# Three transformer layers on one core: first MLP products, router and q, k, v as two float32 products in place of four of rounded operands

## The chip, the cores and the metric

The kernel runs on one core of a Trainium2 chip. A core has five engines with a queue of their own each: TensorE (PE in the profile; its weight loads are listed apart as PEld), VectorE (DVE), ScalarE (ACT), GpSimd (POOL) and SyncE (SP), which here only issues DMAs. The metric is the device time of one execution in microseconds (us), lower is better.

## The reference, cut to what matters

32 sequences of 128 tokens with 144 channels go through three conditioned transformer layers, and then through a rotation. What the change touches are the two products that follow each layer norm: q, k, v, and the first product of the MLP (with four experts and a router in the middle layer).

```python
h = _modulate(_layernorm(x), shift_msa, scale_msa)
qkv = h @ W_qkv + b_qkv                       # 144 -> 432
...
h = _modulate(_layernorm(x), shift_mlp, scale_mlp)
mlp = gelu(h @ W_fc1 + b_fc1) @ W_fc2 + b_fc2 # 144 -> 576 -> 144
...                                           # middle layer:
gate_logits = xf @ w_gate                     # 144 -> 4, top 2 of them
hmid = gelu(einsum('tc,ech->eth', xf, w1) + b1[:, None, :])
```

## The kernel before, in words

The token rows x stay in SBUF (X). Each layer l = 0, 1, 2 has an attention part and an MLP part, and the order of the instructions on each engine is written out by hand.

**Attention.** It runs over `pair(i)`, two sequences at a time (32 sequences, so 16 pairs a layer). DVE normalises a sequence into xh, TensorE turns it (line 1546 for the 128 first channels, 1547 for the rest) and ACT applies scale and shift while it copies the turned rows out of PSUM (`h_modulate`, lines 1198 and 1200). Then comes q, k, v: `qkv_product(P, s)`, two for each pair, 432 output columns each. After it ACT copies q, k and v out, DVE makes low parts of q and k (line 579), TensorE turns them, the scores are computed twice (line 1589 for the row maxima that DVE reduces in line 584, line 1596 for the exponentials), then values, turning back and the projection (lines 1613 to 1645). In the issue order of TensorE the products of pair i+1 stand inside pair i: the first after the second block of scores, the second near the end.

**MLP.** It runs over groups of four sequences (512 tokens), eight a layer. `first(m, par, e)` makes 128 hidden features at a time, with the weights standing still and the 512 tokens moving: 5 tiles a group in layers 0 and 2, 18 in layer 1, that is 8 x (5 + 18 + 5) = 224 tiles, and the router is one more product of four rows a group in layer 1. Each tile goes to one of two PSUM banks (PSA), ACT takes the GELU of it (line 1385), and `second` (line 1833) multiplies by the second weight, in plain float32. In layers 0 and 2 one tile of the first product alternates with one sequence of the second.

**The product.** 144 channels and a row for the bias are 145 rows, more than the 128 of the array. The kernel before splits both operands into a rounded high part and a low rest, in the format float32r (called fp32r in DVE's and ACT's rows; in the rows of TensorE both formats read f32): high weights by high h, low weights by high h, high weights by low h on the first 128 rows, and one product in which the same three pairings of the last 17 rows are stacked into 51 rows. So `split_product` (line 1532) issues four products. The pieces are made by ACT (`h_high`, lines 1212 and 1213: roundings hhi and hshi; `mlp_cast` and `qkv_cast`, the weights) and DVE (`low_parts`, lines 551 and 552: hlo and the stacked h3; `mlp_split`, `qkv_split`). `mlp_cast` and `mlp_split` are spread over eight pairs of each attention.

**Other names.** `keep_warm` issues products of 128 x 256 in plain float32 that nobody reads (line 1512). `skew_products` (lines 1504 and 1506) is a set of plain float32 products with 512 columns on 32 rows of the output, four beside each other. SP loads the weights: `load_raw` puts them into BIG, the last rows three times.

Of the kernel before, what the change touches and what calls it, by code (L numbers as in the profile page):

```python
# [5 lines left out]
F32 = mybir.dt.float32  # L6
# [53 lines left out]
def program(nc, d, out, gates_dram, skew_dram):  # L60
    ctx = ExitStack()
    with ctx:
# [20 lines left out]
        Ahi, Alo = sb("Ahi", [C0, WC], F32R), sb("Alo", [C0, WC], F32R)  # L83
        AW3 = sb("AW3", [128, WC], F32R)
        Mhi, Mlo = sb("Mhi", [C0, WMX], F32R), sb("Mlo", [C0, WMX], F32R)
        MW3 = sb("MW3", [128, WMX], F32R)
# [5 lines left out]
        hf = sb("hf", [128, MT * 128])  # L92
        hs = sb("hs", [S3, MT * 128])
        hshi = sb("hshi", [S3, MT * 128], F32R)
        hhi, hlo = sb("hhi", [128, 2, MT * 128], F32R), sb("hlo", [128, 2, MT * 128], F32R)
        h3 = sb("h3", [128, 2, MT * 128], F32R)
# [30 lines left out]
        def raw(n):  # L127
            return BIG[:, RAW0:RAW0 + n], BIG[0:S3, RAW0 + n:RAW0 + 2 * n]
# [49 lines left out]
        a_cast, a_split = sem("qkv_weights_cast"), sem("qkv_weights_split")  # L178
        m_cast, m_split = sem("mlp_weights_cast"), sem("mlp_weights_split")
# [7 lines left out]
        hf_ready, hhi_ready, h_ready = sem("hf_ready"), sem("hhi_ready"), sem("h_ready")  # L187
        qkv_ps, qk_hi, qk_lo, v_ev, va_set = (sem("qkv_product"), sem("qk_high"), sem("qk_low"), sem("v_ready"), sem("va_set"))
        h3_set, va_zero = sem("h3_set"), sem("values_cleared")
# [89 lines left out]
        def _(sp):  # L279
# [12 lines left out]
            def load_raw(name, n, s):  # L292

                wr, wr3 = raw(n)
                sp.dma_start(wr, d[name][0:C0, :]).then_inc(s, 16)
                for k in range(3):
                    load_rows(sp, wr3[k * C1:(k + 1) * C1, :], d[name], s)
# [23 lines left out]
            for l in range(LAYERS):  # L321
                sp.wait_ge(a_split, 2 * l + 2)
                sp.wait_ge(s_cps, LAYERS)
                load_raw(f"wm{l}", WM[l], ld_wm)
                wait(sp, f2_done, n_unit(l) * MT)
                nt = EXPERTS[l] * FT
# [35 lines left out]
                sp.wait_ge(m_split, 8 * (l + 1))  # L362
# [54 lines left out]
        def _(dve):  # L417
# [3 lines left out]
            V.memset(AW3[:, :].bitcast(F32), 0.0)  # L421
# [57 lines left out]
            def qkv_split(l):  # L479

                wr, wr3 = raw(WQKV)
                dve.wait_ge(a_cast, 2 * l + 2)
                (qk, v), (qk3, v3) = compact(wr, C0), compact(wr3, S3)
                hi, lo, w3 = (t[:, 0:2 * C].rearrange("p (h w) -> p h w", w=HD) for t in (Ahi, Alo, AW3))
                V.tensor_tensor(lo, qk, hi.bitcast(F32), ALU.subtract)
                V.tensor_tensor(Alo[:, 2 * C:WC], v, Ahi[:, 2 * C:WC].bitcast(F32), ALU.subtract).then_inc(a_split, 1)
                m = K[0:S3, K_MW:K_MW + 1]
                V.scalar_tensor_tensor(w3[0:S3], w3[0:S3].bitcast(F32), m, qk3, ALU.mult, ALU.add)
                V.scalar_tensor_tensor(AW3[0:S3, 2 * C:WC], AW3[0:S3, 2 * C:WC].bitcast(F32), m, v3, ALU.mult, ALU.add)\
                    .then_inc(a_split, 1)  # L490

            def mlp_split(l, n8):

                q, n = n8 // 2, WM[l]
                wr, wr3 = raw(n)
                at = slice(q * n // 4, (q + 1) * n // 4)
                dve.wait_ge(m_cast, 8 * l + n8 + 1)
                if n8 % 2 == 0:
                    V.tensor_tensor(Mlo[:, at], wr[:, at], Mhi[:, at].bitcast(F32), ALU.subtract).then_inc(m_split, 1)
                else:  # L500
# [64 lines left out]

            def attention(l):

                def h_second(P):

                    dve.wait_ge(hhi_ready, n_h(l, 0) + P + 1)  # L570
                    n0 = 256 * (P == NP + 1)
# [1671 lines left out]
```

## Time and profile before

| | us |
|---|---|
| median of 3 runs | 1229.36 |
| lowest and highest run | 1226.72, 1230.02 |
| the profiled execution | 1227.06 |
| its span, first to last instruction | 1225.3 |
| PE busy | 1170.6 |
| DVE busy | 928.8 |
| ACT busy | 790.2 |

The profiled execution lies 2.3 us below the median; between its span and its time are 1.8 us. The granted clock of TensorE is 0.994 over the span, so 2.4 GHz practically throughout. A row of TensorE gives the start and the modelled end of a product, and the ends of neighbours overlap; what a product costs a full engine is the distance from its start to the start of the next, and that is how the rows are used below.

### The profile page before, as it was taken

What the parts mean: (1) busy time and instruction counts of PE and PEld (TensorE: products, weight loads), DVE (VectorE), ACT (ScalarE), POOL (GpSimd) and SP (SyncE); (2) the same over time, 40 slices, a digit from 0 to 9 for tenths busy, and PEclk for the clock granted to TensorE, in tenths of its full rate; (3) what the DMA queues carried; (4) which work ended last, traced back from release to release, by engine and by line L of the source; (5) the groups of instructions that cost most, each with busy time, mean ns of one, the idle gap of its engine ahead of it and who ended that gap; (6) DMA issues with size and microseconds to landing.
All of it is one profiled execution on the core that took longest, in us unless ns stands there. A gap on an engine that the chain in (4) does not pass through costs nothing.

```text
span 1225.3 us, 35514 instructions
## 1 busy us (share of the span) xinstructions
PE 1170.6 (96%) x12864; PEld 937.8 (77%) x12864; DVE 928.8 (76%) x2503; ACT 790.2 (64%) x1809; POOL 746.5 (61%) x2055
## 2 busy tenths in 40 slices
PE   5999999999999999999999999999989999999997
PEld 3677777788767777778887888888857777777886
DVE  6899999776579999976558565656599999977432
ACT  3598989766489999873332432342468988875551
POOL 5566566566656656656657666666788888882000
PEclk8999999999999999999999999999999999999999
DMA  6311212333361122132211201111221111100121
GB/s 177 65 16 17 23 17 21 47 95 34 60 130 16 20 18 21 15 50 37 31 7 32 32 6 31 32 15 22 73 50 32 37 31 34 33 21 15 26 49 50
DMA packets 59409, 47.11 MB, mean 38 GB/s; under 512 B 9223, under 2 KB 54842, under 8 KB 58805
## 3 DMA queue, kind: packets, MB, share of 16 engines
q1 hardware_dynamic: 54972, 34.18, 12.2%
q0 software_dynamic: 3488, 8.52, 9.6%
q8 instruction: 105, 1.72, 0.6%
q10 hardware_dynamic: 780, 2.17, 0.5%
q14 instruction: 64, 0.52, 0.1%
HBM read 38.06 MB, written 3.10 MB: 34 GB/s over the span
## 4 chain that ended last, share of the span: by engine, by line
PE 81%; DVE 13%; issue 4%; ACT 2%; DMA 0%; SPq 0%; DVEq 0%; ACTq 0%
PE PSA L1532 16%; PE PS L1833 16%; PE PSA L1589 7%; PE PS L1613 7%; PE PS L1574 6%; PE PS L1532 5%; DVE BIG L584 4%; PE PSB L1801 2%; PE PS L1644 2%; PE PS L1634 2%; PE PS L1512 2%; PE PS L1645 1%; PE PS L1639 1%; PE PS L1850 1%; PE PSB L1596 1%
## 5 line engine op out<-in xcount | busy, mean ns | idle before, releaser
L1385 ACT ACTIVATE BIG<-PSA 128x512 f32<-128x512 f32 (+1 forms) x224 | 132.5, 595 | 247.4 <-PE PSA L1532 247.3
L584 DVE TENSOR_REDUCE BIG<-PSA 128x8 f32<-128x1024 f32 x192 | 234.2, 1220 | 24.0 <-PE PSA L1589 22.5
L1833 PE MATMUL PS<-w,BIG 128*128 128x144 f32 (+1 forms) x1664 | 223.2, 287 | 1.1 <-DVE BIG L870 1.0
L1833 PEld LDWEIGHTS PS<-w,BIG 128*128 128x128 f32 (+1 forms) x1664 | 213.6, 190 | 8.5 <-DVE BIG L870 1.9
L1250 ACT ACTIVATE BIG<-PSB 128x1024 f32<-128x1024 f32 x192 | 195.9, 1020 | 22.7 <-PE PSB L1596 22.6
L1589 PEld LDWEIGHTS PSA<-KK,Q 32*128 32x128 f32 x1536 | 103.1, 185 | 58.2 <-issue 40.8
L1589 PE MATMUL PSA<-KK,Q 32*128 32x128 f32 x1536 | 127.5, 281 | 17.2 <-DVE BIG L584 7.0
L2079 POOL MEMSET qrows<- 128x2 f32 x63 | 6.1, 97 | 208.4 <-DMA VB<-qrows 208.4
L1596 PE MATMUL PSB<-Q,KK 32*128 32x128 f32 x1536 | 127.5, 283 | 0.0
L1574 PE MATMUL PS<-K,qt 128*128 128x128 f32 x768 | 121.6, 283 | 4.1 <-DVE qt L579 2.7
L1613 PE MATMUL PS<-BIG,VA 128*32 128x128 f32 x3072 | 123.7, 279 | 0.0
L1574 PEld LDWEIGHTS PS<-K,qt 128*128 128x128 f32 x768 | 87.6, 142 | 27.1 <-DVE qt L579 15.6
L1532 PE MATMUL PSA<-hhi,Mhi 128*128 128x512 f32 (+1 forms) x224 | 100.0, 446 | 1.5 <-ACT BIG L1385 1.0
L1596 PEld LDWEIGHTS PSB<-Q,KK 32*128 32x128 f32 x1536 | 100.6, 185 | 1.1 <-DVE Q L592 0.6
L2064 POOL TENSOR_TENSOR QU<-qtree 128x72 f32<-128x72 f32 (+5 forms) x288 | 84.4, 293 | 22.6
L1613 PEld LDWEIGHTS PS<-BIG,VA 128*32 128x32 f32 x3072 | 72.2, 109 | 27.0 <-issue 19.7
L1532 PE MATMUL PSA<-hhi,Mlo 128*128 128x512 f32 (+1 forms) x224 | 88.6, 396 | 0.0
L1532 PE MATMUL PSA<-h,MW 128*128 128x512 f32 (+1 forms) x224 | 88.5, 395 | 0.0
L1532 PE MATMUL PSA<-hlo,Mhi 128*128 128x512 f32 (+1 forms) x224 | 88.0, 393 | 0.0
L2064 POOL TENSOR_TENSOR qtree<-QU 128x36 f32<-128x36 f32 (+5 forms) x288 | 72.5, 252 | 22.5
L870 DVE SCALAR_TENSOR_TENSOR BIG<-PS,BIG 128x144 f32<-128x144 f32 x96 | 35.0, 366 | 55.7 <-PE PS L1833 55.6
L592 DVE TENSOR_TENSOR Q<-Q,PS 128x512 fp32r<-128x512 f32 x96 | 65.6, 683 | 7.2 <-PE PS L1624 3.7
(330 smaller groups left out, 3053.2 us busy)
## 6 DMA issues: line engine op xcount, KB each, us to landing
gate<-gates SPq DMA_DIRECT2D x96, 72.0 KB, 2.9
mgate<-gates SPq DMA_DIRECT2D x96, 72.0 KB, 2.8
VB<-skew POOLq DMA_DIRECT2D x16, 288.0 KB, 3.7
Q<-skew SPq DMA_DIRECT2D x32, 128.0 KB, 3.0
X<-in_x SPq DMA_DIRECT2D x4, 576.0 KB, 9.7
out<-X SPq DMA_DIRECT2D x8, 288.0 KB, 3.6
BIG<-in_skew_w SPq DMA_DIRECT2D x2, 1024.0 KB
BIG<-in_wqkv SPq DMA_DIRECT2D x2, 584.0 KB
```

The lines of the kernel that those rows point to most:

```text
L584: V.tensor_reduce(nmax.rearrange("p (s w) -> p s w", w=HP)[:, 2 * a:2 * a + 2, 3 * HD:3 * HD + G], PSA[:, :].rearrange("p (r g k) -> p r g ...
L592: V.tensor_tensor(q, q.bitcast(F32), PS[5][:, 0:128].rearrange("p (o n) -> p o n", o=1).broadcast_to([128, G, 128]), ALU.add).then_inc(mro ...
L870: V.scalar_tensor_tensor(a, ps, cw[:, s * NE + e:s * NE + e + 1], a, ALU.mult, ALU.add).then_inc(acc_done, 1)
L1250: S.activation(PT[:, u % 2, a, :], PSB[:, :], ACT.Exp, scale=float(HD) ** -0.5).then_inc(exp_done, 1)
L1385: S.activation(hm[0:rows, slot, :], PS[(par * FTOT[l] + j) % 2][0:rows, :], gelu).then_inc(gelu_done, 1)
L1532: last = mm(o, a, b, start=(k == 0), stop=(k == 3))
L1574: last = nc.tensor.transpose(turn_bank(pn, j)[:, g * 128:(g + 1) * 128], qt[:, s, j % 2, 4 * g:4 * g + 4, :].rearrange("p h w -> p (h w)") ...
L1589: one = mm(PS[r][:, g * 128:(g + 1) * 128], Q[rows, par, g, q0:q0 + 128], KK[rows, par, g, q0:q0 + 128], start=True, stop=True)
L1596: two = mm(PS[2 + r][:, g * 128:(g + 1) * 128], KK[rows, par, g, q0:q0 + 128], Q[rows, par, g, q0:q0 + 128], start=True, stop=True)
L1613: last = mm(PS[6][p0:p0 + HP, at:at + 128], VA[:, u, G * g + 2 * a + r, :], PT[:, u % 2, a, (G * r + g) * 128:(G * r + g + 1) * 128], star ...
L1833: last = mm(o, hm[0:rows, slot, s * 128:(s + 1) * 128], w2[0:rows, w0 + k, :], start=(k == 0), stop=(k == tiles - 1))
L2064: link(R.tensor_tensor(t, a[:, :, 0:size], a[:, :, size:2 * size], ALU.add))
```

## The change

Both operands are kept as plain float32, in two pieces: the first 128 rows (weights A0w and M0w, tokens h0) and the rest, filled up with zeros to 128 rows (A1w, M1w, h1). Each product is two matmuls in place of four. The roundings (`h_high`, `mlp_cast_h`), the low parts (`low_parts`, `h_second`) and the splits of the weights (`mlp_cast`, `mlp_split`, `qkv_split`) are gone; ACT's scale and shift writes h0 and h1 itself. What is left of the work on weights is a compacting copy for q, k, v (`qkv_compact`, ACT). The MLP weights are loaded straight into M0w and M1w, which is issued after the last layer's second products are done (f2_done), and the last rows are loaded once and not three times. Semaphores of the removed steps go, and h_ready now counts ACT's scale and shift.

```diff
-            def split_product(o, weights, w, par, n0, n, weights_moving=False):
-
-                high, low, stacked = weights
-                pairs = ((high[:, w], hhi[:, par, n0:n0 + n]), (low[:, w], hhi[:, par, n0:n0 + n]),
-                         (high[:, w], hlo[:, par, n0:n0 + n]), (stacked[:, w], h3[:, par, n0:n0 + n]))
-                for k, (a, b) in enumerate(pairs):
-                    if weights_moving:
-                        a, b = b, a
-                    last = mm(o, a, b, start=(k == 0), stop=(k == 3))
-                return last
+            def weights_product(o, weights, w, par):
+
+                for k, (a, b) in enumerate(zip(weights, (h0, h1))):
+                    last = mm(o, a[:, w], b[:, par, :], start=(k == 0), stop=(k == 1))
+                return last
...
-                    split_product(qkv_bank(pn, s)[:, 0:WC], (Ahi, Alo, AW3), slice(0, WC), P % 2, s * 128, 128,
-                                  weights_moving=True).then_inc(qkv_ps, 1)
+                    tokens = slice(s * 128, (s + 1) * 128)
+                    mm(qkv_bank(pn, s)[:, 0:WC], h0[:, P % 2, tokens], A0w[:, :], start=True, stop=False)
+                    mm(qkv_bank(pn, s)[:, 0:WC], h1[:, P % 2, tokens], A1w[:, :], start=False, stop=True).then_inc(qkv_ps, 1)
...
-            def low_parts(par, n0, n1):
-                V.tensor_tensor(hlo[:, par, n0:n1], hf[:, n0:n1], hhi[:, par, n0:n1].bitcast(F32), ALU.subtract)
-                V.scalar_tensor_tensor(h3[0:S3, par, n0:n1], hshi[:, n0:n1].bitcast(F32), K[0:S3, K_MH:K_MH + 1], hs[:, n0:n1],
-                                       ALU.mult, ALU.add).then_inc(h_ready, 1)
...
-                    S.activation(hhi[:, 0 if P >= NP else P % 2, n0:n0 + 256], hf[:, n0:n0 + 256], ACT.Copy)
-                    S.activation(hshi[:, n0:n0 + 256], hs[:, n0:n0 + 256], ACT.Copy).then_inc(hhi_ready, 1)
...
-                load_raw(f"wm{l}", WM[l], ld_wm)
+                sp.wait_ge(s_const, 3)
                 wait(sp, f2_done, n_unit(l) * MT)
+                sp.dma_start(M0w[:, 0:WM[l]], d[f"wm{l}"][0:C0, :]).then_inc(ld_wm, 16)
+                load_rows(sp, M1w[0:C1, 0:WM[l]], d[f"wm{l}"], ld_wm)
```

In the MLP of layer 0 this is a stretch of TensorE's issue order before (PSA are the two banks of the first product, w the second weights, BIG the hidden features):

```order
L1532 MATMUL PSA<-hhi,Mhi 128x512
L1532 MATMUL PSA<-hhi,Mlo 128x512
L1532 MATMUL PSA<-hlo,Mhi 128x512
L1532 MATMUL PSA<-h,MW 128x512
L1833 MATMUL PS<-w,BIG 128x144 x5
L1532 MATMUL PSA<-hhi,Mhi 128x512
L1532 MATMUL PSA<-hhi,Mlo 128x512
L1532 MATMUL PSA<-hlo,Mhi 128x512
L1532 MATMUL PSA<-h,MW 128x512
L1833 MATMUL PS<-w,BIG 128x144 x5
```

and the same stretch of the changed kernel:

```order
L1419 MATMUL PSA<-h,M0w 128x512
L1419 MATMUL PSA<-h,M1w 128x512
L1720 MATMUL PS<-w,BIG 128x144 x5
L1419 MATMUL PSA<-h,M0w 128x512
L1419 MATMUL PSA<-h,M1w 128x512
L1720 MATMUL PS<-w,BIG 128x144 x5
```

Four issued products with 512 columns have become two, and their neighbours stay where they were.

In an attention pair this stands on TensorE around the first product of q, k, v before (128 x 432; K is the identity, so its rows are turns of tiles):

```order
L1532 MATMUL PS<-Ahi,hhi 128x432
L1532 MATMUL PS<-Alo,hhi 128x432
L1532 MATMUL PS<-Ahi,hlo 128x432
L1532 MATMUL PS<-AW,h 128x432
L1634 MATMUL PS<-K,BIG 128x128 x2
L1613 MATMUL PS<-BIG,VA 32x128 x8
L1624 MATMUL PS<-K,BIG 128x128
L1639 MATMUL PS<-K,BIG 128x128
L1640 MATMUL PS<-K,BIG 17x128
L1574 MATMUL PS<-K,qt 128x128 x4
```

and now:

```order
L1449 MATMUL PS<-A0w,h 128x432
L1450 MATMUL PS<-A1w,h 128x432
L1522 MATMUL PS<-K,BIG 128x128 x2
L1501 MATMUL PS<-BIG,VA 32x128 x8
L1512 MATMUL PS<-K,BIG 128x128
L1527 MATMUL PS<-K,BIG 128x128
L1528 MATMUL PS<-K,BIG 17x128
L1462 MATMUL PS<-K,qt 128x128 x4
```

Again only the products themselves differ. One more row of TensorE's order before, warming products (K is the identity) between the turns of q and k and the scores of the first pair:

```order
L1512 MATMUL PSB<-K 128x256 x5
```

The program issues five of them there.

## Rows read from the trace of the kernel before

**Rows 1.** The page, each engine: busy us, share of the span, instructions.

```profile
PE 1170.6 (96%) x12864; PEld 937.8 (77%) x12864; DVE 928.8 (76%) x2503; ACT 790.2 (64%) x1809; POOL 746.5 (61%) x2055
```

**Rows 2.** The page, the chain that ended last: shares by engine.

```profile
PE 81%; DVE 13%; issue 4%; ACT 2%; DMA 0%; SPq 0%; DVEq 0%; ACTq 0%
PE PSA L1532 16%; PE PS L1833 16%; PE PSA L1589 7%; PE PS L1613 7%; PE PS L1574 6%; PE PS L1532 5%; DVE BIG L584 4%; PE PSB L1801 2%; PE PS L1644 2%; PE PS L1634 2%; PE PS L1512 2%; PE PS L1645 1%; PE PS L1639 1%; PE PS L1850 1%; PE PSB L1596 1%
```

**Rows 3.** That chain in order of time: start us, us, what.

```profile
36.66 2.16 PE PSB L1512 x10
...
590.15 3.74 PE PSA L1532 x16
...
595.90 4.12 PE PS L1833 x32
```

**Rows 4.** Timeline, TensorE, skew products: start us, us, engine, line, names, shape.

```profile
315.78 0.62 PE L1506 MATMUL PSB<-w,sc 17*32 17x512 f32 x2
...
316.23 0.59 PE L1506 MATMUL PSB<-w,sc 17*32 17x512 f32 x2
```

**Rows 5.** Timeline, TensorE, a tile of the MLP of layer 0.

```profile
254.28 0.49 PE L1532 MATMUL PSA<-hhi,Mhi 128*128 128x512 f32 x1
254.60 0.40 PE L1532 MATMUL PSA<-hhi,Mlo 128*128 128x512 f32 x1
...
255.30 1.39 PE L1833 MATMUL PS<-w,BIG 128*128 128x144 f32 x10
```

**Rows 6.** Timeline, TensorE: product of q, k, v, neighbour, the next pair's product.

```profile
128.43 0.47 PE L1532 MATMUL PS<-Ahi,hhi 128*128 128x432 f32 x1
...
129.32 0.38 PE L1634 MATMUL PS<-K,BIG 128*128 128x128 f32 x2
...
140.56 0.46 PE L1532 MATMUL PS<-Ahi,hhi 128*128 128x432 f32 x1
```

**Rows 7.** Products by tile hhi: count, ns min/median/max, first and last start.

```profile
L1532 PE MATMUL PSA<-hhi,Mhi x224: 392/446/508, 240.2 to 1200.9; 128*128 128x512 f32 x104, 128*64 128x512 f32 x8
...
L1532 PE MATMUL PS<-Ahi,hhi x93: 362/461/466, 21.5 to 1074.7; 128*128 128x432 f32 x93
...
L1532 PE MATMUL PSB<-hhi,Mhi x8: 391/391/484, 550.3 to 841.6; 128*4 128x512 f32 x8
...
L1532 PE MATMUL PSB<-Ahi,hhi x3: 432/454/709, 27.3 to 873.5; 128*128 128x432 f32 x3
```

**Rows 8.** Groups by line and shape: one kind of turn on TensorE.

```profile
L1546 PE MATMUL PS<-K,xh 128*128 128x128 f32 x108 | 27.1, 277 | 1.4 <-DVE xh L548 1.4
```

**Rows 9.** Stretches (attention 0, MLP 0, MLP 1): length, busy us by engine, clock.

```profile
120.00:140.00 20.00, 19.79 (x299) 15.35 (x294) 19.19 (x44) 18.62 (x46) 10.81 (x30) 1.00 0.28 25
...
270.00:290.00 20.00, 20.00 (x133) 17.87 (x132) 13.77 (x48) 13.44 (x33) 11.38 (x32) 1.00 0.39 37
...
667.00:711.00 44.00, 44.00 (x432) 38.15 (x431) 25.91 (x74) 16.49 (x34) 28.79 (x79) 1.00 0.20 25
```

**Rows 10.** Waits of TensorE's weight loads, 60 to 226 us: total, times, longest.

```profile
PEld PSA L1589 <- DVE BIG L584: 3.8, 15, 0.9
PEld PS L1574 <- DVE qt L579: 3.6, 13, 0.4
```

**Rows 11.** The same for the MLP of layer 1, 552 to 885 us.

```profile
PEld PSA L1532 <- ACT BIG L1385: 12.5, 62, 1.4
...
PEld PS L1833 <- DVE BIG L870: 1.9, 4, 0.8
```

**Rows 12.** Groups by line, 60 to 226 us: count, busy us, mean ns, idle.

```profile
L552 DVE SCALAR_TENSOR_TENSOR h<-hshi,K,hs 51x256 fp32r<-51x256 f32 x13 | 6.5, 501 | 0.0
L551 DVE TENSOR_TENSOR hlo<-hf,hhi 128x256 fp32r<-128x256 f32 x14 | 6.3, 447 | 0.0
...
L1212 ACT ACTIVATE hhi<-hf 128x256 fp32r<-128x256 f32 x14 | 6.0, 430 | 0.0
```

**Rows 13.** Timeline, TensorE, the first product of the program.

```profile
21.49 0.47 PE L1532 MATMUL PS<-Ahi,hhi 128*128 128x432 f32 x1 [1.62 <-DVE h L552]
```

More of the change, by code:

```diff
@@ L295, in load_raw @@
                 sp.dma_start(wr, d[name][0:C0, :]).then_inc(s, 16)
-                for k in range(3):
-                    load_rows(sp, wr3[k * C1:(k + 1) * C1, :], d[name], s)
+                load_rows(sp, wr3, d[name], s)
             def load_wp(l):
@@ L690, in gated_at, with passage @@
                     gated(tail_bank(b)[:, 0:C], gate[:, u, :], b)
-                def passage(rows, low):
+                def passage(rows):
                     b = NB - 4
-                    h_second(NL - 1)
                     gated_at(b, 0)
@@ L709, in passage @@
                         rows(2, 0)
-                        low(1, 1)
                     gated_at(b + 3, 3)
-                    if l == 1:
-                        low(1, 1)
                     update(b + 3)
-                return pair, qk_low, h_second, passage
+                return pair, qk_low, passage
             def mlp(l, nxt):
                 if nxt:
-                    next_pair, next_low, next_second, next_passage = nxt
+                    next_pair, next_low, next_passage = nxt
                 def mlp_rows(m, par, part=range(MT)):
@@ L1093, in dense_step @@
                         next_low(NP * (l + 1), 1)
-                return mlp_rows, mlp_low, mlp_step if l == 1 else dense_step, mlp_out
+                return mlp_rows, mlp_step if l == 1 else dense_step, mlp_out
             attentions = [attention(l) for l in range(LAYERS)]
             for l in range(LAYERS):
-                pair, passage = attentions[l][0], attentions[l][3]
-                rows, low, step, mlp_out = mlp(l, attentions[l + 1] if l + 1 < LAYERS else None)
+                pair, passage = attentions[l][0], attentions[l][2]
+                rows, step, mlp_out = mlp(l, attentions[l + 1] if l + 1 < LAYERS else None)
                 if l == 0:
@@ L1124, in _ @@
                         rows(1, 1, range(2 * (i - NP + 2), 2 * (i - NP + 3)))
-                passage(rows, low)
+                passage(rows)
                 for m in range(NM + (1, 0, 2)[l]):
@@ L1139, in _ @@
             act.dma_start(wr, d["wqkv0"][0:C0, :]).then_inc(ld_wq, 16)
-            for k in range(3):
-                load_rows(act, wr3[k * C1:(k + 1) * C1, :], d["wqkv0"], ld_wq)
+            load_rows(act, wr3, d["wqkv0"], ld_wq)
             act.wait_ge(s_const, 2)
@@ L1328, in passage @@
                     oT_copy(b + 3, 1)
[L1329 to L1331 removed]
+                return pair, h_modulate, qkv_high, qk_double, qk_copy, passage
             def mlp(l, nxt):
                 if nxt:
[L1336 removed]
+                    next_pair, next_modulate, next_qkv_high, next_double, next_copy, next_passage = nxt
                 def next_first():
@@ L1540, in turn @@
                     if P < 2:
[L1541 removed]
+                        wait(pe, h_ready, n_h(l, 0) + P)
                     else:
```

194 lines of the change are left out of this document (53 added, 141 removed).

## The prediction

> **What bounds the kernel now.** I read the page first. The busy table has TensorE busy for 96% of the span and no other engine above 76% [rows 1], and the chain that ended last runs over TensorE for 81% of the span, 16% of it through line 1532 in the MLP and 5% through the same line in attention [rows 2]. These are the products that the change replaces, so they lie on the path. Since modelled ends overlap, a busy share is no proof; I checked it by stretches. In the MLP parts TensorE shows no gap at all, 20.00 of 20.00 us and 44.00 of 44.00, while DVE and ACT have 30% or more of the time free [rows 9]. In attention TensorE is busy for 19.79 of 20 us, but DVE for 19.19 and ACT for 18.62 [rows 9]: three engines that are nearly full, and there I have to ask which of them sets the length of a pair. The granted clock is 1.00 in all three stretches, the 2.4 GHz level, so the change has no cold stretch to win back or to lose.
>
> **What one product costs now.** Sixteen records of line 1532 in a row are four tiles and take 3.74 us in the chain [rows 3]: 0.935 us a tile, 0.234 us for one matmul with 512 columns. In layer 0 the distance from a tile's start to its neighbour's is 1.02 us, because the first matmul (254.28) starts under the end of the neighbour before and the second comes 0.32 us later [rows 5]; the overlap would be there for the new tile as well. For q, k, v the distance is 0.89 us, from 128.43 to 129.32 [rows 6]; four times 432 columns at the same rate are 0.79, and 0.1 us goes with the beginning. A pair takes 12.13 us, from one first product to the next (128.43 to 140.56) [rows 6].
>
> **What a plain float32 product costs.** This is the number on which all hangs, and the trace has it for other operands. The order has five warming products of 128 x 256 in plain float32 in the first pair, and the profile shows ten records for them, in 2.16 us [rows 3]. So a plain float32 product is two records of 0.216 us for 256 columns, 0.432 us a product. That is 1.69 ns a column, against 0.234 / 512 = 0.457 ns a column in float32r: 3.7 times. The second product of the MLP says the same: 32 records of 144 columns (16 issued products) take 4.12 us [rows 3], 0.129 us a record and 1.79 ns a column a product. The same count tells it from a turn through the identity, of which the kernel issues 36 a layer and the profile shows 108 in all [rows 8]: a turn has one record, a product two.
>
> For 512 columns the lower price is twice the one of 256: 0.432 us a record. The upper one is the skew products, which have 512 columns and start 0.45 us apart [rows 4], four of them side by side on a quarter of the array each, which may cost something of its own. The operands of the change are full tiles like the warming ones, so I take 0.432 and keep 0.45 for the range.
>
> The Trainium skill, "FP8 and Floating Point Precision", section TensorE Precision Notes, states that true FP32 takes four passes through the array; at 2.4 GHz I estimate from that 4 x 512 / 2.4 = 853 ns a product and 1.71 us a tile, where the rows give 1.73. It is the rule that speaks against this change: four issued matmuls become two, but the passes double. Another rule of the skill would price a pass lower: "TensorE: Matmul & The Clock Gate", section Back-to-back issue gap, has a sustained 131 ns for 512 columns. No row here bears that out, a matmul of 512 columns takes 234 ns in this trace.
>
> **The change part by part.**
> - *First products and router.* New: 2 products x 2 records x 0.432 = 1.728 us a tile. Old: 0.935. Growth 0.793 us. There are 224 tiles and 8 router products [rows 7]; the router's four rows don't make it cheaper, since the 512 tokens move. 232 x 0.793 = 184 us. In the MLP TensorE has no gap in which this could lie, so all of it counts.
> - *q, k, v.* A record of 432 columns is 0.216 x 432 / 256 = 0.3645 us, four of them 1.458, with the same 0.1 us at the beginning 1.56. Old: 0.89. Growth 0.67 us, and 93 + 3 = 96 products [rows 7]: 64 us. Whether it all counts depends on the pair. The first product of a pair is followed by a chain through two engines: ACT copies q and k, DVE makes the low parts, and TensorE waits for them with the turn (line 1574 <- line 579). That chain moves by the whole 0.67. Behind the second product stands the turn of the row maxima, and the trace shows waits on the row maxima (line 584) in only some of the pairs: 3.8 us in about 14 pairs, and 3.6 us for line 579 [rows 10], together 0.54 us a pair. Only waits that don't follow the product itself can take it up. I take 0.15 us a pair, 7 us in 48 pairs; the bounds are none and all, 0.54 x 48 = 26 us.
> - *Low parts of h (DVE) and roundings (ACT), gone.* 0.45 + 0.50 us by their rows on DVE and about 0.86 on ACT for each pair [rows 12], some 45 and 41 us of busy time in attention alone, more with the MLP and the weights. Their cover is TensorE, which is the longer one now and gets longer: worth nothing. Had DVE set the length of the pair, the gain would be up to 45 us; but then TensorE's weight loads would wait for DVE for more than half a microsecond in a pair of 12.
> - *Splits and casts of weights, gone.* DVE and ACT again, spread over eight pairs: nothing.
> - *Waits that open up in the MLP.* In layer 1 the loads for line 1532 wait for the GELU 62 times, 12.5 us in all, and line 1833 waits 1.9 us for sums [rows 11]. The first don't show in the distances: from 254.60 to 255.30 three matmuls take 0.70 us, 0.233 each [rows 5], and four tiles without any wait would take 3.73 of the 3.74 us [rows 3]. I count nothing for them, 12 us as a bound. The waits for DVE I count as absorbed by longer products before them: those 1.9 us, and of the 1.4 us that the turns in attention wait for xh [rows 8] 1 us.
> - *The start.* The first product waits 1.62 us for the last low part [rows 13], behind ACT's rounding. Both go. In return the first products take longer. I take 2 us off.
> - *Loads.* SP issues the MLP weights after the previous layer's second products, some 200 us before the passage where TensorE waits for them. Ahead of the gates of the first sequences they put no more bytes than before, fewer in fact: nothing.
>
> **The sum.** 184 + 64 - 7 - 2 - 1 - 2 = 236 us. On the profiled execution, 1227.06 us, that is 1463; the median of the runs lies 2.3 us above the profiled one, so 1465.
>
> **The rivals.**
> 1. *Attention is bound by DVE and ACT, and the longer products fill gaps there.* For it: 96% and 93% busy in attention, and the relief above. Against it: TensorE waits for DVE for only 0.54 us a pair [rows 10], and the first product sits in a chain. In the strongest form the products of attention cost nothing at all, and 184 - 5 = 179 us are left: 1229.4 + 179 = 1408. In a form that takes all the waits of rows 10 and 11, 26 + 12 + 5 = 43 are absorbed: 248 - 43 = 205, 1434.
> 2. *A product is one record* (the other side). If the two operands in question were compiled like the turns, one record of 0.432 us for 512 columns, a tile would be 0.864 in place of 0.935 and q, k, v 0.73 + 0.1 in place of 0.89. That is 232 x 0.071 + 96 x 0.06 = 22 us saved, plus perhaps 12 of DVE's relief in attention: 1195. It decides at 0.234 us x 2 = 0.468 us a record. Against it stand the counts of rows 3: the warming products too have the identity as an operand and show two records each, so only turns are treated otherwise.
> 3. *A record costs the 0.45 us of the skew products and nothing is absorbed.* 232 x 4 x 0.018 = 17 more, 96 x 4 x 0.015 = 6, and the 12 us come back: 1465 + 35 = 1500.
>
> **How the numbers follow.** The forecast, TensorE-bound throughout, has 0.85. Rival 1 has 0.06, most of it in its weak form, rival 2 has 0.03, and rival 3 in its full form 0.06. Cases of slower are 0.96 or more; for "within 0.3%", about what a measurement of this kernel can tell from no change, gains and losses would have to cancel by chance: 0.01. The range goes from the weak form of rival 1, 1434, towards the full form of rival 3, drawn in a little since that end adds up two bounds: 1434 to 1494.
>
> **What would show it.** In the trace after: two records for each new product, 464 x 2 in the MLP and 192 x 2 in attention, 0.43 us apart for 512 columns and 0.365 for 432. In the MLP of layer 0 the 1.02 us from a tile to its neighbour [rows 5] become 1.8. A pair of attention grows from 12.1 us to 13.3 or 13.4, and DVE's share there falls from 96% to near 80%. ACT's waits for TensorE grow in the MLP. It would be wrong if the records lie closer together than 0.42 us, if each product shows one record only, or if a pair of attention grows by less than a microsecond; that last would mean that DVE and not TensorE set its length.

## The result and the profile after

| | before | after |
|---|---|---|
| median, us | 1228.04 (1226.28 to 1230.02) | 1451.25 (1449.91 to 1454.91) |
| profiled execution, us | 1227.06 | 1454.91 |
| its span, us | 1225.3 | 1453.1 |

The ratio is 1.1827, with a 95% interval of 1.1808 to 1.1847: the changed kernel is 223 us slower. The prediction said 1465, slower, with a range of 1434 to 1494. The kernel before has a fourth execution here, hence its median of 1228.04 and not 1229.36. One execution of e8 below is left out of all comparisons, since it took 1605.6 us at a granted clock of 0.654, the other five 1234.6 to 1238.1 us at 0.988 to 0.993.

The page of the changed kernel, each engine (busy us, share of the span, instructions), and the chain that ended last, by engine and by line (1419: first products of the MLP, 1720: its second products, 1449 and 1450: q, k, v):

```profile
PE 1413.2 (97%) x12864; PEld 943.1 (65%) x12864; DVE 851.1 (59%) x2317; ACT 743.3 (51%) x1635; POOL 718.7 (49%) x2055
...
PE 93%; DVE 5%; issue 2%; ACT 1%; DMA 0%; SPq 0%; DVEq 0%; ACTq 0%
PE PSA L1419 27%; PE PS L1720 14%; PE PS L1501 7%; PE PSA L1477 7%; PE PS L1462 6%; PE PS L1449 5%; PE PS L1450 5%; PE PS L1532 2%; PE PSB L1688 2%; PE PS L1522 2%; PE PS L1533 2%; PE PS L1404 1%; PE PS L1527 1%; PE PSB L1484 1%; PE PS L1737 1%
```

Against [rows 1] TensorE is 243 us busier, DVE 78 and ACT 47 us less. The count of records on TensorE is the same 12864: two issued products took the place of four, and each shows as two. The chain lies on TensorE for 93% in place of the 81% of [rows 2], and DVE's share fell from 13% to 5%.

The records by tile: count, ns min/median/max, first and last start.

```profile
L1419 PE MATMUL PSA<-h,M0w x448: 590/592/697, 256.3 to 1428.6; 128*128 128x512 f32 x139, 128*64 128x512 f32 x11
L1419 PE MATMUL PSB<-h,M0w x16: 592/592/593, 619.0 to 1014.7; 128*4 128x512 f32 x16
...
L1449 PE MATMUL PS<-A0w,h x186: 526/526/630, 19.7 to 1275.2; 128*128 128x432 f32 x186
L1449 PE MATMUL PSB<-A0w,h x6: 526/564/927, 25.9 to 1059.3; 128*128 128x432 f32 x6
```

448 + 16 = 464 and 186 + 6 = 192 are twice the counts of [rows 7]. The chain in the MLP of layer 1, then the timeline of TensorE in the MLP of layer 0 and in a pair of attention 0 (start us, us, ...):

```profile
645.60 6.87 PE PSA L1419 x16
652.46 3.92 PE PS L1720 x32
```

```profile
288.37 1.02 PE L1419 MATMUL PSA<-h,M0w 128*128 128x512 f32 x2
289.23 1.02 PE L1419 MATMUL PSA<-h,M1w 128*128 128x512 f32 x2
290.09 1.39 PE L1720 MATMUL PS<-w,BIG 128*128 128x144 f32 x10
291.31 1.02 PE L1419 MATMUL PSA<-h,M0w 128*128 128x512 f32 x2
```

```profile
107.44 0.99 PE L1449 MATMUL PS<-A0w,h 128*128 128x432 f32 x2
108.27 0.89 PE L1450 MATMUL PS<-A1w,h 128*128 128x432 f32 x2
109.00 0.38 PE L1522 MATMUL PS<-K,BIG 128*128 128x128 f32 x2
```

Sixteen records are four tiles here too, and take 6.87 us where [rows 3] has 3.74: 1.718 us a tile against 0.935. In layer 0 a tile reaches to its neighbour in 290.09 - 288.37 = 1.72 us, where [rows 5] has 1.02. A product of q, k, v reaches to the turn behind it in 109.00 - 107.44 = 1.56 us, against 0.89 [rows 6].

Stretches of attention 0 after (length, busy us of PE, PEld, DVE, ACT, POOL, granted clock, DMA share, GB/s):

```profile
60.00:80.00 20.00, 19.70 (x275) 13.62 (x267) 15.02 (x35) 16.20 (x38) 13.37 (x40) 1.00 0.17 13
80.00:100.00 20.00, 19.36 (x239) 13.28 (x235) 16.26 (x36) 15.29 (x35) 10.75 (x33) 1.00 0.26 17
120.00:140.00 20.00, 19.69 (x249) 13.69 (x248) 15.78 (x36) 15.31 (x35) 11.14 (x35) 1.00 0.23 17
```

DVE, at 19.19 of 20 in [rows 9], is at 15 to 16 and ACT likewise, and TensorE at 19.4 to 19.7: of the three nearly full engines one is left.

Where the 227.8 us between the two spans went, from distances between starts in the timelines of TensorE (q, k, v: from the 26th last product of a layer to the last, 25 distances or 12.5 pairs; MLP: from the start of the first tile to the start of the last; all in us). The short ways from the last product to the MLP, and the end, are left out. The other kernels are those of the next section:

| stretch | before | after | e3 | e1 | e2 | e6 | e7 |
|---|---|---|---|---|---|---|---|
| start, up to the pairs | 67.8 | 66.7 | 63.0 | 64.9 | 63.5 | 65.2 | 66.3 |
| 12.5 pairs, attention 0 | 153.1 | 169.4 | 152.9 | 169.4 | 153.5 | 150.5 | 156.1 |
| MLP 0 | 87.7 | 118.1 | 86.1 | 86.1 | 118.3 | 72.1 | 86.9 |
| MLP 0 to pairs | 39.4 | 42.3 | 38.9 | 41.6 | 39.8 | 39.4 | 40.5 |
| 12.5 pairs, attention 1 | 153.7 | 169.1 | 152.9 | 169.5 | 152.8 | 150.4 | 157.7 |
| MLP 1 | 330.2 | 449.0 | 329.7 | 328.5 | 449.1 | 302.1 | 330.0 |
| MLP 1 to pairs | 48.4 | 51.0 | 45.9 | 50.9 | 51.0 | 43.5 | 49.1 |
| 12.5 pairs, attention 2 | 155.4 | 169.0 | 156.1 | 169.8 | 152.9 | 151.0 | 160.7 |
| MLP 2 | 106.3 | 133.4 | 104.6 | 104.6 | 133.4 | 123.1 | 105.3 |

The MLP grew by 30.4 + 118.9 + 27.1 = 176.4 us, the steady pairs by 16.3 + 15.4 + 13.6 = 45.3, and all else, which holds the other 21 products of q, k, v and the last tile of each MLP, by 6.

### The profile page after: what moved, and what is told of

It reads as the page before. It is cut to its first block, busy times and chain, and to the rows that moved or that the text cites. A ratio compares the mean times of both kernels' runs of the same rounds, so it can differ in the third digit from the quotient of the medians.

```text
span 1453.1 us, 35015 instructions
## 1 busy us (share of the span) xinstructions
PE 1413.2 (97%) x12864; PEld 943.1 (65%) x12864; DVE 851.1 (59%) x2317; ACT 743.3 (51%) x1635; POOL 718.7 (49%) x2055
## 3 DMA queue, kind: packets, MB, share of 16 engines
q8 instruction: 105, 1.72, 0.5%
## 4 chain that ended last, share of the span: by engine, by line
PE 93%; DVE 5%; issue 2%; ACT 1%; DMA 0%; SPq 0%; DVEq 0%; ACTq 0%
PE PSA L1419 27%; PE PS L1720 14%; PE PS L1501 7%; PE PSA L1477 7%; PE PS L1462 6%; PE PS L1449 5%; PE PS L1450 5%; PE PS L1532 2%; PE PSB L1688 2%; PE PS L1522 2%; PE PS L1533 2%; PE PS L1404 1%; PE PS L1527 1%; PE PSB L1484 1%; PE PS L1737 1%
## 5 line engine op out<-in xcount | busy, mean ns | idle before, releaser
L1419 PE MATMUL PSA<-h,M0w 128*128 128x512 f32 (+1 forms) x448 | 233.0, 601 | 0.0
L1419 PE MATMUL PSA<-h,M1w 128*128 128x512 f32 (+1 forms) x448 | 228.7, 592 | 0.0
L1419 PEld LDWEIGHTS PSA<-h,M1w 128*128 128x128 f32 (+1 forms) x448 | 83.3, 186 | 109.0 <-issue 109.0
L1419 PEld LDWEIGHTS PSA<-h,M0w 128*128 128x128 f32 (+1 forms) x448 | 74.3, 186 | 66.4 <-issue 63.8
L809 DVE TENSOR_TENSOR BIG<-PS,mgate 128x144 f32<-128x144 f32 x64 | 19.6, 307 | 125.3 <-PE PS L1720 125.2
L1951 POOL TENSOR_TENSOR QU<-qtree 128x72 f32<-128x72 f32 (+5 forms) x288 | 79.4, 276 | 22.6
L1135 ACT ACTIVATE qt<-PS 128x288 fp32r<-128x288 f32 x93 | 41.5, 447 | 95.7 <-PE PS L1450 95.5
```

The costliest lines, as they stand in the source:

```text
L1419: last = mm(o, a[:, w], b[:, par, :], start=(k == 0), stop=(k == 1))
L1951: link(R.tensor_tensor(t, a[:, :, 0:size], a[:, :, size:2 * size], ALU.add))
```

## The experiments

The changed kernel does two things at once: it makes the products longer and takes work from DVE and ACT. The theory of the prediction was that TensorE's growth is paid in full and the relief is worth little. Its first rival was that attention hangs on DVE and ACT. Four kernels set the two effects apart. The kernel before, run beside them, had 1227.8 us.

**e3: the steps gone, four products kept.** The changed kernel, but with four float32r products per tile; rounded weights again come from ACT.

```diff
-                for k, (a, b) in enumerate(zip(weights, (h0, h1))):
-                    last = mm(o, a[:, w], b[:, par, :], start=(k == 0), stop=(k == 1))
+                for k, (a, b) in enumerate(((0, h0), (0, h0), (0, h0), (1, h1))):
+                    last = mm(o, weights[a][:, w], b[:, par, :], start=(k == 0), stop=(k == 3))
```

> Only the removal: four matmuls of rounded operands everywhere, as many and as wide as before, low parts left out, and no low-part, rounding or split step on h and on the q, k, v weights (ACT still rounds the MLP weights). TensorE theory: the removed steps were hidden, so 1215 to 1226 us (2 us of the start and the few waits for DVE come back). DVE theory: 48 pairs shorter by up to 0.95 us each: 1180 to 1195 us.

Measured: 1214.1 us (1213.1 to 1217.0), ratio 0.9888 (0.9869 to 0.9907). Removing the steps is worth 13.8 us, which is 0.9 us beyond the TensorE theory's interval and far from the 33 us and more of the DVE theory. The page, and TensorE's weight loads waiting in attention 0 (60 to 220 us: total, times, longest):

```profile
PE 1164.0 (96%) x12864; PEld 935.0 (77%) x12864; DVE 846.6 (70%) x2317; ACT 741.3 (61%) x1659; POOL 724.0 (60%) x2055
```

```profile
PEld PS L1476 <- DVE qt L536: 3.6, 13, 0.4
...
PEld PSA L1491 <- DVE BIG L541: 2.7, 13, 0.4
```

DVE has lost 82 us of work [rows 1], and a pair in attention 0 is as long as before (152.9 against 153.1). The wait for the low parts of q and k is the 3.6 us of [rows 10], to the digit, and that for the row maxima fell from 3.8 to 2.7. So the pairs gave nothing. On the profiled spans 12.5 us are gone: the start (4.8), the entry into attention 2 (2.5), the MLPs of layers 0 and 2 (1.6 and 1.7), and small pieces. Waits of TensorE for the low part itself are only a part of it. In the kernel before they are, over the whole span,

```profile
PE PS L1532 <- DVE h L552: 2.8, 4, 1.6
```

The longest stands at the start, and there the granted clock differs too: in 20 to 40 us it is 0.74 before and 0.91 in e3. If TensorE is paced by its clock there, that is 0.17 x 20 = 3.4 us of the 4.8, an estimate.

**e1: float32 in q, k, v alone; e2: in the MLP and router alone.** Each is e3 with one of the two loops as the changed kernel has it (e2 also loads the MLP weights straight and so has no rounding of them on ACT). The line for q, k, v that is in e1 and not in e2:

```diff
-                    for k, (a, b) in enumerate(((h0, A0w), (h0, A0w), (h0, A0w), (h1, A1w))):
-                        last = mm(qkv_bank(pn, s)[:, 0:WC], a[:, P % 2, tokens], b[:, :], start=(k == 0), stop=(k == 3))
+                    mm(qkv_bank(pn, s)[:, 0:WC], h0[:, P % 2, tokens].bitcast(F32), A0w[:, :], start=True, stop=False)
+                    mm(qkv_bank(pn, s)[:, 0:WC], h1[:, P % 2, tokens].bitcast(F32), A1w[:, :], start=False, stop=True).then_inc(qkv_ps, 1)
```

> The change for q, k and v alone: two plain float32 products there; first MLP products and router are four matmuls of rounded operands with 512 columns again, as many as before, but the low parts are left out (the same rounded operand stands in for them), so DVE's and ACT's steps on h are gone as in the changed kernel; ACT's rounding of the MLP weights stays. If TensorE sets the time and costs add up, this is the kernel before plus what the stretches around attention grew by in the two traces, 51 us: 1275 to 1283 us. If the relief of DVE and ACT were worth its busy time in the MLP too, it would be under 1265.

> The change for the first MLP products and the router alone: two plain float32 products there; q, k and v are four matmuls of rounded operands with 432 columns as before, low parts left out, DVE's and ACT's steps on h and on the weights gone. TensorE theory: before plus the 176 us by which the three stretches of first products grew: 1397 to 1406 us, and a pair of attention of 11.9 to 12.1 us. If DVE set the pair before, the steps that are gone shorten it to 11.3 us or less, and the whole to 1365 to 1380 us.

Measured: e1 1272.6 us (1271.0 to 1278.0), ratio 1.0375 (1.0348 to 1.0403); e2 1396.7 us (1395.1 to 1399.2), ratio 1.1367 (1.1348 to 1.1386). e2 is 0.3 us below the interval of the theory, far above the rival's. e1 falls between the two expectations, 2.4 us below the theory's interval and 7.6 above the rival's bound. Against e3 the products cost 58.5 us in attention (96 x 0.61) and 182.6 in the MLP (232 x 0.787). The parts add up to 1214.1 + 58.5 + 182.6 = 1455.2, 4 us above the 1451.25 of both together. On the spans of the profiled executions they add up to 1453.8 against 1453.1, so the 4 us are no more than the spread of the executions (e1 alone has 7 us).

**e4: the changed kernel with the removed work put back** on tiles nobody reads.

```diff
+            def spare(n):
+                j = slot()
+                V.tensor_tensor(sd[:, j, 0:n], zd[:, 0:n], zd[:, 0:n], ALU.subtract)
+                V.scalar_tensor_tensor(sd[0:S3, j, 600:600 + n], zd[0:S3, 0:n], K[0:S3, K_MH:K_MH + 1], zd[0:S3, 0:n], ALU.mult, ALU.add)
...
+                S.activation(sa[:, j, 0:n], zd[:, 0:n], ACT.Copy)
+                S.activation(sa[0:S3, j, 600:600 + n], zd[0:S3, 0:n], ACT.Copy).then_inc(a_sp, 1)
```

> The changed kernel with DVE's and ACT's removed steps put back as work on spare tiles that nobody waits for: the same forms at the same places, for h in attention (256 columns) and in the MLP (512), and for the MLP weights. TensorE theory: 1449 to 1456 us, no change from the changed kernel. If TensorE is no longer far ahead of DVE in attention, each pair would grow by the part of the 0.8 us that finds no gap: up to 1485 us.

Measured: 1454.2 us (1452.4 to 1454.4), inside the TensorE theory's interval. It is 2.9 us above the median of the changed kernel and inside the range of its executions. The page:

```profile
PE 1413.5 (97%) x12864; PEld 942.2 (65%) x12864; DVE 918.1 (63%) x2472; ACT 789.3 (54%) x1789; POOL 733.8 (51%) x2055
```

67 us more on DVE and 46 on ACT cost 3 us, hardly clear of the spread. In the kernel before the same steps cost 13.8 us (e3). Two things differ between the cases: the steps stood in a chain between ACT's scale and the product, and TensorE was shorter. That the pairs gave nothing in e3 speaks for the place in the chain, at the entries into the loops; a kernel with four products and the steps put back off the path, which would tell the two apart, was not run.

**e5: one float32 product of two left out** in the MLP and router.

```diff
-                for k, (a, b) in enumerate(zip(weights, (h0, h1))):
-                    last = mm(o, a[:, w], b[:, par, :], start=(k == 0), stop=(k == 1))
+                last = mm(o, weights[0][:, w], h0[:, par, :], start=True, stop=True)
```

> The changed kernel with the second float32 product of each MLP tile and of the router left out (so the last 16 channels and the bias are missing from the MLP); q, k, v are whole. Theory (TensorE-bound, one float32 product of 512 columns costs two records of 0.43 us): 232 products x 0.86 = 199 us off the changed kernel's 1451, so 1252, 1245 to 1262; the distance from a tile's first product to its neighbour in the MLP of layer 0 falls from 1.8 to about 0.95 us. Rival (the MLP is partly set by the GELU on ScalarE or by VectorE, and the long products only cover that): less comes back, 1270 to 1300, and TensorE's weight loads wait for ScalarE for more than 20 us.

Measured: 1264.0 us (1261.7 to 1266.6); 187 us came back, not 199. It misses the theory's range by 2 us and doesn't reach the rival's. The timeline in the MLP of layer 0, and the chain in layer 1:

```profile
300.58 1.02 PE L1418 MATMUL PSA<-h,M0w 128*128 128x512 f32 x2
301.44 1.39 PE L1719 MATMUL PS<-w,BIG 128*128 128x144 f32 x10
302.67 1.02 PE L1418 MATMUL PSA<-h,M0w 128*128 128x512 f32 x2
```

```profile
590.50 4.48 PE PSA L1418 x10
```

From tile to neighbour are 0.86 us, and from tile to tile 2.09 against 2.94: the price of a product is the 0.86 of the theory where tiles alternate with second products. I had written 0.95 for the first distance; that held an allowance for overlap that isn't there. In layer 1 ten records (five tiles, one behind the other) take 4.48 us, 0.896 a tile, and the page's group of these loads names ScalarE's GELU:

```profile
L1418 PEld LDWEIGHTS PSA<-h,M0w 128*128 128x128 f32 (+1 forms) x448 | 69.1, 185 | 75.8 <-ACT BIG L1279 47.2
```

The rival's sign, over 20 us of loads waiting for ScalarE, is there. 0.037 us for 144 tiles of layer 1 are 5 of the 12 us. Another 4 lie between profiled executions and medians: on the spans 191.7 us came back (1453.1 - 1261.4). By the starts of the tiles the MLP of layer 0 gave 32.6 of 39 x 0.859 = 33.5 us, that of layer 1 124.2 of 129.7, and that of layer 2 31.1 of 33.5. Why layer 2 gave less stays open.

**e6: two float32r products everywhere.** The opposite direction: what would be gained if TensorE were relieved?

```diff
-                for k, (a, b) in enumerate(((0, h0), (0, h0), (0, h0), (1, h1))):
-                    last = mm(o, weights[a][:, w], b[:, par, :], start=(k == 0), stop=(k == 3))
+                for k, (a, b) in enumerate(((0, h0), (1, h1))):
+                    last = mm(o, weights[a][:, w], b[:, par, :], start=(k == 0), stop=(k == 1))
```

> Two matmuls in float32r in place of four everywhere, with rounded operands and the low parts left out (so the products have lower precision); the VectorE steps are gone too. It asks how much time the products could give if they were cheap. Theory 1 (TensorE sets everything down to that length): against the run with four float32r products and no steps, 1214 us, 232 x 2 x 0.234 + 96 x 2 x 0.198 = 147 us less, 1068 (1060 to 1080), a pair of attention 11.3 us. Theory 2 (in attention VectorE and ScalarE are nearly full, and become the bound as soon as TensorE gets shorter): the MLP gives its 108 us, attention little of its 38: 1085 to 1110, a pair 11.6 us or longer, and TensorE's waits for VectorE and ScalarE in attention grow several times.

Measured: 1178.0 us (1177.7 to 1181.1), ratio 0.9600 (0.9574 to 0.9626). Both expectations were too low, by 68 us and more. Of the kernels here only e10, which leaves half of the rotation out, is faster; both pay with the precision of the low parts. TensorE's waits over the whole span, attention 0 by stretch, and the MLP of layer 1 by stretch:

```profile
PE PSB L1801 <- POOL qexponents L2035: 30.3, 1, 30.3
PE PS L1668 <- issue: 10.8, 6, 2.7
...
PE PSA L1432 <- ACT BIG L1292: 9.3, 39, 1.1
PE PS L1541 <- DVE BIG L563: 8.2, 42, 0.4
```

```profile
80.00:100.00 20.00, 19.47 (x297) 14.66 (x297) 18.11 (x42) 18.30 (x42) 10.73 (x34) 1.00 0.30 22
```

```profile
580.00:620.00 40.00, 36.02 (x323) 30.19 (x323) 28.10 (x76) 13.14 (x28) 27.04 (x61) 0.96 0.17 18
```

Of 147 us on paper 36 arrived. In attention 12.5 pairs fell by 2.4 to 5.1 us in place of 25 x 2 x 0.198 = 9.9: TensorE waits for DVE (line 541, row maxima; line 563, the normalised values) and ACT is at 18.3 of 20. In the MLP of layer 1 28 us came of 71. A tile is now 2 x 0.234 us, less than the 0.59 of ACT's GELU that frees its bank, but the waits behind the GELU are a part only: in this MLP TensorE stands for 28 of 302 us (4 in e3), 8.6 of them in front of tiles behind the GELU, 5.7 behind DVE's sums and 10.8 in front of the turns of line 1668, for which the profile names nobody; and the granted clock is 0.97 over it, 1.00 in e3. And there is a third bound that nobody had named: GpSimd, which works out the rotation for the end of the program in one long chain, done at 1079.9 us here. TensorE stands for 30.3 us until then.

**e9 and e10: is it GpSimd?** e9 is e6 with four products in q, k, v; e10 is e6 with half of GpSimd's last loop.

```diff
-                for j in reversed(range(0, VG, 2)):
+                for j in reversed(range(0, VG, 4)):
```

> Two float32r matmuls in the MLP and the router as in the run with two rounded products (1178 us), but four again for q, k, v (low parts left out). In that run TensorE waited 30.3 us for GpSimd's last step, which came at 1080 us. Theory (that chain of GpSimd sets the end): the 10 us that attention gave up to there only made the wait longer, so four products in attention cost nothing, 1178, 1174 to 1183, and the wait for GpSimd is about 20 us. Rival (the wait is a side effect, TensorE sets the end): the 10 us that attention gained, or the 38 us of the full sum, come back: 1188 to 1216.

> The run with two rounded products everywhere, and every second step of GpSimd's last loop (16 of 32, 7.3 us each) left out, so the rotation comes out wrong and GpSimd is done about 116 us sooner. Theory (the 30.3 us that TensorE waited for GpSimd are lost there and nothing else stands behind them): 1178 - 30 = 1148, 1144 to 1153, and no wait for GpSimd. Rival (behind GpSimd stands another engine that is as late): 1160 to 1178. In neither does it come near 1068, since attention and the MLP of layer 1 keep what VectorE and ScalarE took from the sum.

Measured: e9 1183.8 us (1182.3 to 1185.4), e10 1148.9 us (1146.4 to 1149.4). The wait of TensorE in e9, and GpSimd's last step (count, ns min/median/max, first and last start) in e9 and in e10:

```profile
PE PSB L1801 <- POOL qexponents L2035: 24.0, 1, 24.0
```

```profile
L2035 POOL MEMSET qexponents<- x1: 98/98/98, 1085.1 to 1085.1; 128x1 f32 x1
```

```profile
L2035 POOL MEMSET qexponents<- x1: 98/98/98, 967.8 to 967.8; 128x1 f32 x1
```

e10 fits to a microsecond: without GpSimd's lateness 29 us are gained, and nothing stands behind it. In e9 the 192 extra matmuls cost 5.8 us, 0.8 above the interval, and 5.2 of it is that GpSimd itself was done later (1085.1 against 1079.9), why is open. In the kernel before, this chain ends at 1111.2 us, and TensorE asks for it at 1117.4:

```profile
1111.17 0.10 POOL L2134 MEMSET qexponents<- 128x1 f32 x1
```

```profile
1117.38 0.27 PE L1900 MATMUL PSB<-K,UT 64*128 64x64 f32 x1
```

So the kernel before has 6 us there. In e3, 12 us shorter, GpSimd was no bound, because its own chain ended sooner too, at 1085.1, and TensorE asks for it at 1104.7. This goes through all kernels: where DVE has 840 to 852 us of work it ends between 1074.8 and 1085.1, with the work put back (e4, 918 us) at 1089.7, and with the 927 to 953 us of the kernel before, e7 and e8 between 1101.4 and 1111.2. That DVE's work slows GpSimd fits this in the large, though e7, with the most work on DVE (953 us), ends 10 us before the kernel before; it was not tried apart.

**e7: how near is DVE to the bound in the kernel before?** Two spare reductions in each pair.

```diff
+            def spare():
+                wait(dve, d_sp, calls[0])
+                calls[0] += 1
+                V.tensor_reduce(sd[:, :], K[:, 0:256], AX.X, ALU.max).then_inc(d_sp, 1)
```

> The kernel before with two spare reductions of 128 x 256 on VectorE added in each attention pair, 0.7 to 0.8 us of its time a pair, read by nobody. VectorE is busy 96% of a pair of 12.13 us, so it has 0.4 to 0.5 us free. Theory (TensorE sets the pair, VectorE is a close second): only what goes beyond the free time lengthens the pair, 0.3 to 0.4 us x 48 = 15 to 20 us, 1240 to 1250. Rival 1 (the pair is already set by VectorE): all of it counts, 0.75 x 48 = 36, about 1264. Rival 2 (VectorE has slack that the busy share hides): within 3 us of 1228.

Measured: 1241.3 us (1238.2 to 1247.6), ratio 1.0134 (1.0099 to 1.0168) against 1226.3. The added group, and a stretch of attention 0:

```profile
L562 DVE TENSOR_REDUCE sd<-K x99: 391/401/412, 17.2 to 1096.6; 128x1 f32<-128x256 f32 x99
```

```profile
100.00:120.00 20.00, 19.67 (x283) 15.19 (x284) 19.72 (x50) 17.73 (x44) 13.71 (x40) 1.00 0.17 17
```

15 us in 48 pairs, 0.31 a pair for 0.80 of added work (12.3 us in the 37.5 pairs of the table, 0.33): as if DVE had about half a microsecond free in a pair and the rest counted. The theory held; with one amount of added work the run can't tell whether every further one counts in full.

**e8: a version that could beat both.** e3 had shown 4.8 and 2.5 us at entries, behind the chain rounding, low part, product. So the first two products of each attention are made in plain float32 straight from the tokens, all others as before. Each is two blocks of columns, 288 and 144, read straight from the raw weights, and two matmuls a block; and the MLP weights are loaded only after them, since they go to the same place.

```diff
+                        for at, w, w3 in ((slice(0, 2 * C), qk, qk3), (slice(2 * C, WC), v, v3)):
+                            mm(o[:, at], hf[:, tokens], w, start=True, stop=False)
+                            last = mm(o[:, at], hs[0:C1, tokens], w3, start=False, stop=True)
```

> The kernel before, but the first of the 16 products of q, k, v in each layer (two sequences) is made in plain float32 straight from the unrounded tokens and raw weights; rounding and low parts are skipped for it alone. Theory (part of what the steps cost lies in the entry into each attention, where TensorE waits for the chain rounding, low part, product: 4.8 us at the start and 2.5 at the last entry came back when the steps went): the entries give 4 to 7 us, and six products cost 6 x 0.61 = 4 us more: 1223 to 1228, a small gain. Rival (the entries are set by the weights or by the pairs behind): no gain, and the six products cost their 4 us: 1229 to 1233.

Measured: 1237.6 us at the median (1234.6 to 1238.1), ratio 1.0082 (1.0057 to 1.0107) against 1226.3: slower, and by more than the rival allowed. The entry into attention 1 in the timeline of TensorE, first in the kernel before, then in e8, then stretches of e8:

```profile
329.57 0.47 PE L1532 MATMUL PS<-Ahi,hhi 128*128 128x432 f32 x1 [0.55 <-DVE h L552]
...
331.62 1.39 PE L1833 MATMUL PS<-w,BIG 128*128 128x144 f32 x10
```

```profile
328.35 0.66 PE L1577 MATMUL PS<-BIG,hf 128*128 128x288 f32 x2
328.94 0.76 PE L1578 MATMUL PS<-BIG,hs 17*128 17x288 f32 x2
329.63 0.51 PE L1577 MATMUL PS<-BIG,hf 128*128 128x144 f32 x2
...
332.78 2.46 PE L1853 MATMUL PS<-w,BIG 128*128 128x144 f32 x10
```

```profile
328.00:332.00 4.00, 4.00 (x16) 1.98 (x14) 2.84 (x10) 2.17 (x5) 3.29 (x11) 1.00 0.27 60
332.00:336.00 4.00, 4.00 (x19) 3.70 (x20) 0.83 (x3) 0.94 (x3) 3.26 (x10) 0.64 0.55 156
```

The product starts 1.2 us sooner than in the kernel before, as intended; the wait of 0.55 us is gone, and the tile ahead of it was 0.5 us earlier. But two plain products take 4.43 us here (328.35 to 332.78) where two of the old take 2.05 (329.57 to 331.62): 1.2 us more for each, where the expectation had 0.61. At the entry into attention 2, at a granted clock of 1.00 throughout, it is 2.16 us against 0.79 and 2.17 against 0.89. The matmuls on 17 rows cost as much as those on 128 (328.94 to 329.63 is 0.69 us for 288 columns; on 128 rows it is 0.59 in the first product and 0.70 in the second), and both cost more a column than the full tiles of the changed kernel. So the products take back more than the wait they save. Behind them at this entry the granted clock is 0.64 for four microseconds, partly the 1.2 GHz level, so that ten records of 144 columns take 2.46 us and not 1.39. Up to the next turns of xh (337.44 against 334.61) that costs another 1.7 us. Whether the few rows are what lowers the clock, and whether the gaps in the raw weights are what makes the products long, was not tried.

## Why the prediction was right, point by point

**The bound** was read rightly: no gap of TensorE in the MLP [rows 9], so its growth counts nearly in full, and no rival's time came near.

**The price of a record**, taken from the warming products of [rows 3], was 0.432 us for 512 columns; it is 1.718 / 4 = 0.4295. Growth of a tile: 0.793 predicted, 0.783 measured. The skew products of [rows 4], the upper bound, were not the measure. Against e3 the whole term is 182.6 us where the prediction had 184. The Trainium skill's rule of four passes ("FP8 and Floating Point Precision", section TensorE Precision Notes), from which I had estimated 1.71 us a tile, agrees with the 1.718.

**q, k, v.** A steady pair of attention 0 grew by 16.35 / 12.5 = 1.31 us, 0.654 a product, where 0.667 was predicted, so the 0.15 us that waits in a pair should have absorbed weren't there. In the other two layers they were: the pairs grew by 1.23 and 1.09 us, and the mean of the three is 1.21, where 2 x 0.67 - 0.15 = 1.19 was predicted. That the mean comes so near is partly luck, since the waits from which the 0.15 was taken are those of attention 0. A pair takes 13.45 us at the median in each layer, just above the 13.3 to 13.4 of the prediction, where the kernel before has 12.13, 12.21 and 12.25.

**The absorbed time** was too small in the sum. Full price on the spans is 96 x 0.654 + 232 x 0.783 = 244.4, and 227.8 was paid: 16.6 us absorbed where the sum had 12. Of it 3.8 are in the pairs of attentions 1 and 2. The MLP stretches hold 229 of the 232 products and took in 2.9 us (179.3 less 176.4), all of it in layer 2. The other 9.9 are at the start and the entries, where 21 products of q, k, v and three tiles should have cost 16.1 and the time grew by 6.2; the sum had 2 there, for the start.

**The clock** was put at nothing ("no cold stretch to win back or to lose"), from three stretches at 1.00. The start was not among them: in 20 to 40 us the granted clock is 0.74 before, 0.91 after (rows below). e3's 4.8 us at the start have the same two clocks.

**The rest of the difference** is the way from one execution to the median. On the profiled scale the prediction was 1463 and the run 1454.9: 8 us, of which 3.6 is price and 4.6 absorption. The median lies another 3.7 below its profiled run, where I had added 2.3. The profiled execution had a granted clock of 0.996, the three others 0.999 or 1.000, and its trace shows a cold piece in the MLP of layer 1:

```profile
774.65 3.87 PE L1737 MATMUL PS<-w,BIG 128*128 128x144 f32 x16 [2.00 <-DVE BIG L813]
```

```profile
776.00:778.00 2.00, 2.00 (x10) 2.00 (x10) 0.46 (x1) 0.00 (x0) 1.71 (x6) 0.50 0.00 0
```

TensorE stood 2.00 us for DVE's sums, and the sixteen records behind that took 3.87 us, most of them at the 1.2 GHz level, where thirty-two take 3.92 at the other (652.46 above). That the other executions lack this piece fits their clock; they have no trace that would show it.

**"Cover is TensorE: worth nothing"** holds for DVE's and ACT's time under the longer TensorE (e4: about 3 us for 113 us of work). In the kernel before the removed steps were worth 13.8 us (e3), where the sum had 5 in three terms (2 for the start, 2 and 1 for waits for DVE). That their chain is the reason is in part argued, as said at e3.

**The first rival**, attention bound by DVE and ACT, is wrong for this change and right for its reverse: e7 puts DVE within half a microsecond of a pair of 12, and in e6 a pair got shorter by 0.2 to 0.4 us only. For ACT there is no run of its own, only its 18.3 of 20 us in e6. **What would show it** came as written: two records each, DVE near 80% in attention. The distance of tile to neighbour is 1.72 and not 1.8, as the second matmul starts 0.86 us behind the first without the extra 0.1. ACT's idle time before the GELU grew as said: 247.4 us by the page's group before, and after

```profile
L1279 ACT ACTIVATE BIG<-PSA 128x512 f32<-128x512 f32 (+1 forms) x224 | 133.6, 596 | 426.6 <-PE PSA L1419 426.6
```

## What to carry to other kernels

Count the records of each product in the profile before trusting its count in the code: half as many issued matmuls were 1.84 times the TensorE time, and five warming products already in the trace gave the price to within 1%. Where three engines are nearly full, the question has a direction: a longer TensorE was paid nearly in full (1.21 of 1.31 us a pair), a shorter one stopped within 0.2 to 0.4 us a pair, and after that at a chain on GpSimd that no busy share had shown. A step is not priced by its busy time: 113 us of DVE and ACT time off the path cost about 3 us under the longer TensorE, while the same steps between a scale and a product, under the shorter one, cost 14. And a price per column holds for the form it was taken from: the same float32 in e8, in blocks of 288 and 144 columns from raw weights, cost 2.2 us a product and not 1.5.

## What the runs showed of the hardware that I had not expected

**The clock at the start.** In 20 to 40 us the granted clock is 0.74 before and 0.91 after (before first, then after):

```profile
20.00:40.00 20.00, 16.47 (x111) 11.89 (x112) 12.25 (x39) 7.82 (x21) 13.55 (x40) 0.74 0.26 44
```

```profile
20.00:40.00 20.00, 17.44 (x118) 10.82 (x118) 10.30 (x30) 7.68 (x20) 13.42 (x41) 0.91 0.32 61
```

In the kernel before TensorE had stood 1.62 us for the low part ahead of this [rows 13]. It is not the longer products alone that raise the clock: e3, with four short ones, has 0.91 there too, e1 1.00, e7, with the chain of the kernel before, 0.91, and e6, without it, 0.74. With one traced execution of each, what decides it stays open.

**The clock after a wait.** In e6, before and behind the 30.3 us in which TensorE stood, the stretches are

```profile
1050.00:1080.00 30.00, 0.00 (x0) 0.00 (x0) 3.00 (x9) 0.39 (x1) 25.13 (x70) 0.57 0.11 20
1080.00:1084.00 4.00, 3.98 (x16) 3.45 (x17) 2.25 (x11) 0.60 (x1) 0.00 (x0) 0.50 0.00 0
1084.00:1088.00 4.00, 4.00 (x29) 3.83 (x28) 0.31 (x1) 1.68 (x4) 0.00 (x0) 0.88 0.02 4
1088.00:1100.00 12.00, 11.38 (x88) 9.31 (x88) 5.45 (x17) 6.25 (x16) 0.00 (x0) 1.00 0.15 25
```

so the first 4 us of work ran at the 1.2 GHz level, as had the last part of the wait. And in the MLP of layer 1 of e6, with TensorE at 36 of 40 us, it was 0.96 and not 1.00.
